# Bias products moved to the layers' seams, an r product moved to another bank, and ScalarE's tables loaded by name

**Trace summary.** How to read it: one execution, slowest core, us unless ns; L and a number is a source line. 1 busy time by engine, 2 the same in 40 slices (tenths; PEclk the granted TensorE clock), 3 DMA queues, 4 the chain that set the end, 5 groups by cost and what they waited for, 6 DMA issues and landing times.

```text
span 978.6 us, 11330 instructions
## 1 busy us (share of the span) xinstructions
PE 931.6 (95%) x3178; PEld 486.3 (50%) x3178; DVE 645.6 (66%) x1281; ACT 459.8 (47%) x752; POOL 104.9 (11%) x87
## 2 busy tenths in 40 slices
PE   7999999999999999998999989899999999889998
PEld 2566656665666656665444633333333333334443
DVE  3555566566656566553544565899999999846665
ACT  3533233331433243331011224888888888785321
POOL 0000000000000000000000001233332424401000
PEclk9999999999999999998999999999999999999999
DMA  9200000000000003000555320000000000032333
GB/s 356 95 1 1 1 1 4 1 1 1 0 3 0 0 1 89 1 1 21 138 145 143 94 65 1 0 1 1 0 1 0 1 0 1 0 88 47 76 86 97
DMA packets 17504, 38.19 MB, mean 39 GB/s; under 512 B 2416, under 2 KB 2672, under 8 KB 16944
## 3 DMA queue, kind: packets, MB, share of 16 engines
q1 hardware_dynamic: 17456, 37.61, 13.9%
HBM read 36.16 MB, written 1.44 MB: 38 GB/s over the span
## 4 chain that ended last, share of the span: by engine, by line
PE 74%; DVE 11%; ACT 8%; issue 6%; DMA 0%; DVEq 0%; SPq 0%; ACTq 0%
PE bank L383 11%; PE bank L391 6%; PE bank L501 6%; PE bank L508 5%; PE bank L375 5%; PE bank L423 3%; PE bank L406 3%; PE bank L405 3%; PE bank L393 3%; PE bank L739 3%; PE bank L364 3%; PE bank L757 3%; PE bank L403 3%; PE bank L632 2%; PE bank L745 2%
## 5 line engine op out<-in xcount | busy, mean ns | idle before, releaser
L925 ACT ACTIVATE feat<-bank 128x512 f32<-128x512 f32 x128 | 75.7, 597 | 178.5 <-PE bank L383 178.3
L383 PE MATMUL bank<-stack,wfeat 128*128 128x512 f32 x256 | 127.5, 603 | 0.7 <-DVE stack L1446 0.7
L1452 DVE TENSOR_TENSOR scores<-bank,consts 128x384 f32<-128x384 f32 x128 | 71.0, 555 | 55.8 <-PE bank L393 53.3
L391 PE MATMUL bank<-feat 128*128 128x256 f32 x256 | 83.8, 409 | 4.7 <-DVE scores L1452 4.7
L1541 DVE SCALAR_TENSOR_TENSOR hh<-bank,gb 128x512 f32<-128x512 f32 x64 | 44.1, 690 | 55.1 <-PE bank L501 54.2
L916 ACT ACTIVATE stack<-bank 64x512 f32<-64x512 f32 x64 | 37.8, 591 | 87.7 <-PE bank L375 87.7
L632 PE MATMUL bank<-wk,wrwkv 128*128 128x512 f32 x128 | 62.8, 613 | 8.3 <-DVE wk L1715 7.0
L391 PEld LDWEIGHTS bank<-feat 128*128 128x128 f32 x256 | 40.4, 189 | 57.4 <-issue 36.8
L501 PE MATMUL bank<-nrm,wmoe 128*128 128x512 f32 (+1 forms) x128 | 67.1, 610 | 0.0
L508 PE MATMUL bank<-hh,wmoe 128*128 128x512 f32 x128 | 64.4, 593 | 0.0
L1458 DVE TENSOR_SCALAR den<-bank 128x4 f32<-128x4 f32 x64 | 10.3, 162 | 81.8 <-PE bank L406 81.8
(11 more groups left out here) (186 smaller groups left out, 1777.0 us busy)
## 6 DMA issues: line engine op xcount, KB each, us to landing
gb<-gates SPq DMA_DIRECT2D x96, 256.0 KB, 4.2
wrwkv<-in_wrwkv_dram SPq DMA_DIRECT2D x1, 3328.0 KB, 18.8
wgu<-in_wgu_dram SPq DMA_DIRECT2D x1, 1088.0 KB, 20.6
x<-in_x_dram SPq DMA_DIRECT2D x4, 256.0 KB, 4.9
wmoe<-in_keys_dram SPq DMA_DIRECT2D x1, 1024.0 KB, 9.5
wmoe<-in_vals_dram SPq DMA_DIRECT2D x1, 1024.0 KB, 11.4
out_dram<-x SPq DMA_DIRECT2D x4, 256.0 KB, 6.5
wdn<-in_wdn_dram SPq DMA_DIRECT2D x1, 576.0 KB, 21.5
```

Of the source, the lines that this page charges most:

```text
L383: pe.matmul(bank[FEAT[f % 2]][:, :], wfeat[:, h, :], stack[:, s, h, :], start=True, stop=True).then_inc(S["feat_done"], 1)
L391: pe.matmul(bank[SC][:, 0:T], fk[:, b * T:b * T + P], fq[:, b * T:(b + 1) * T], start=True, stop=True)
L925: act.activation(feat[:, p % 2, (f // 2) % 2, f % 2, :], bank[FEAT[f % 2]][:, :], ACT.Exp).then_inc(S["feat_exp"], 1)
L1452: dve.tensor_tensor(scores[:, i, :], bank[SC][:, 0:3 * P], causal, ALU.mult).then_inc(S["masked"], 1)
```

**Timings so far.**

| | before |
|---|---|
| device time, median of 3 runs | 980.57 us (976.17 to 984.98) |
| profiled execution | 980.45 us, span 978.6 us |
| TensorE matmuls busy | 931.6 us (95%) |
| VectorE busy | 645.6 us (66%) |
| ScalarE busy | 459.8 us (47%) |
| GpSimd busy | 104.9 us (11%) |
| chain that ended last | PE 74%, DVE 11%, ACT 8%, issue 6% |

**Reference program.**

```python
x = layernorm(x, ln0_w, ln0_b)
for l in range(L):                                   # L = 4
    h = layernorm(x, ln1_w[l], ln1_b[l])
    ...                                              # xk, xv, xr: h mixed with h one token earlier
    k, v, r = xk @ Wk[l].T, xv @ Wv[l].T, sigmoid(xr @ Wr[l].T)
    x = x + (r * wkv(time_decay[l], time_first[l], k, v)) @ Wo[l].T
    h = layernorm(x, ln2_w[l], ln2_b[l])
    ...                                              # xck, xcr, mixed likewise
    x = x + sigmoid(xcr @ Wcr[l].T) * (square(relu(xck @ Wck[l].T)) @ Wcv[l].T)
```

**Patch.** The bias products of layer 0 stay at the seam; those of layers 1 to 3 go into the loop, one layer at the third item of the layer before, and VectorE copies them there one layer at a time. The r product gets its own semaphore, and that of item 1 goes to k's bank (4), before its v product. At the seam the chunks of the last expert group come in another order among the first items. In the tail ScalarE's tables are loaded by name, the relus of the last item's feed-forward stand before and between the first two silus, and four orders change.

```diff
@@ -269,6 +269,7 @@
         ITEMS = L * NG
         BV, BCK, BR, BCR = 0, 1, 5, 6
         LAST = ITEMS - NG
+        BIAS_AT = 2
         LN_SIDE, SIDE, LN_LATE = 0, 7, 5
...
@@ -579,19 +580,20 @@
                 pe.matmul(bank[VAR][:, :], mean, sq1, start=True, stop=True).then_inc(S["var1"], 1)
 
             def kvr(n, i):
-                b, src = ((KCR, xk), (OV, xv), (RCV if n else CEN2, xr))[i]
+                b, src = ((KCR, xk), (OV, xv), ((CEN2, KCR, RCV)[min(n, 2)], xr))[i]
                 pe.wait_ge(S["mixed1"], 3 * n + i + 1)
                 if n == 0 and i == 1:
                     pe.wait_ge(S["ln_logged"], norm_twice(NG - 1))
                 if n == 0 and i == 2:
                     pe.wait_ge(S["bias_taken"], 2)
                 if n == 1 and i == 2:
-                    pe.wait_ge(S["x2_added"], NG + 1)
+                    pe.wait_ge(S["y_done"], 2)
                 if n >= 1:
                     pe.wait_ge(S[("y_done", "x_mid", "r_bounded")[i]], n)
                 if n >= 2 and i != 1:
                     pe.wait_ge(S[("cr_bounded", "", "kv_gated")[i]], n - 1)
-                pe.matmul(bank[b][:, :], wrwkv[:, n // NG, i, :], src, start=True, stop=True).then_inc(S["kvr_done"], 1)
+                pe.matmul(bank[b][:, :], wrwkv[:, n // NG, i, :], src, start=True,
+                          stop=True).then_inc(S["r_done" if i == 2 else "kv_projected"], 1)
...
@@ -606,6 +608,8 @@
                     pe.wait_ge(S["r_bounded"], 1)
                 if n == 1:
                     pe.wait_ge(S["ln_logged"], norm_twice(NG))
+                if n % NG == BIAS_AT and n // NG + 1 < L:
+                    pe.wait_ge(S["bias_taken"], 2 * (n // NG + 2))
                 pe.matmul(bank[CEN2][:, :], center, rs[:, g * G:(g + 1) * G], start=True,
                           stop=True).then_inc(S["centered2"], 1)
...
@@ -616,6 +620,8 @@
 
             def ffn_gate(n):
                 pe.wait_ge(S["mixed2"], 2 * n + 2)
+                if n == 0:
+                    pe.wait_ge(S["r_bounded"], 2)
                 if n == ITEMS - 1:
                     pe.wait_ge(S["ck_relu"], FC * n + 3)
...
@@ -636,6 +642,8 @@
                 pe.wait_ge(S["ck_squared"], 2 * n + j // 2 + 1)
                 if j == 0:
                     pe.wait_ge(S["r_bounded"], min(n + 2, ITEMS))
+                    if n == 0:
+                        pe.wait_ge(S["x2_added"], NG + 1)
                     if n == ITEMS - 1:
                         pe.wait_ge(S["kv_gated"], n)
                 mm = pe.matmul(bank[RCV][:, :], wrwkv[:, n // NG, 9 + j, :], ckr[:, j, :], start=(j == 0),
...
@@ -650,6 +658,10 @@
             def variance_moe1(j, b):
                 variance_group(norm_moe1(j), SIDE1[0], b)
 
+
+            def chunk(c):
+                last_down(c - 2)
+                last_up(c)
 
             center1(0)
             last_up(0)
@@ -660,46 +672,49 @@
             last_up(1)
             last_down(0)
             variance_group(norm_twice(NG - 1), SIDE0[0], OV)
-            biases(1)
             kvr(0, 0)
-            biases(2)
-            biases(3)
+            last_up(2)
             kvr(0, 1)
+            kvr(0, 2)
 
             center1(1)
-            last_up(2)
-            last_down(1)
-            kvr(0, 2)
+            chunk(3)
+            chunk(4)
             variance1(1)
-            for c in range(3, 6):
-                last_up(c)
-                last_down(c - 1)
-            output(0)
-            last_up(6)
+            chunk(5)
+            chunk(6)
             last_down(5)
             kvr(1, 0)
-            for c in range(7, 9):
-                last_up(c)
-                last_down(c - 1)
-            center2(0)
+            last_up(7)
+            chunk(8)
+            last_down(7)
+            output(0)
             last_up(9)
             last_down(8)
+            kvr(1, 2)
+            last_up(10)
+            last_down(9)
+            center2(0)
+            last_up(11)
+            last_down(10)
+            kvr(1, 1)
             variance2(0)
-            kvr(1, 1)
 
             for s in range(2, ITEMS):
                 do(center1, s)
                 if s == 2:
-                    last_up(10)
-                    last_down(9)
-                    last_up(11)
-                    last_down(10)
+                    last_up(12)
+                    last_down(11)
                     variance1(2)
-                    for c in range(12, C0):
+                    for c in range(13, C0):
                         last_up(c)
                         last_down(c - 1)
                     last_down(C0 - 1)
-                do(kvr, s - 1, 2)
+                else:
+                    do(kvr, s - 1, 2)
+                if (s - 1) % NG == BIAS_AT and (s - 1) // NG + 1 < L:
+                    pe.wait_ge(S["normed2"], s - 1)
+                    biases((s - 1) // NG + 1)
                 if s > 2:
                     do(variance1, s)
                 do(ffn_up, s - 2, 0)
...
@@ -765,11 +780,11 @@
             for j in range(FC):
                 ffn_up(A, j)
             ffn_gate(A)
-            ffn_down(A, 0)
-            ffn_down(A, 1)
             pe.wait_ge(S["rgate_in"], 16)
             pe.wait_ge(S["ln_logged"], norm_moe1(1))
             logits(NG + 1, E1, LN_SIDE, 1)
+            ffn_down(A, 0)
+            ffn_down(A, 1)
             output(Z)
             center2(Z)
...
@@ -993,12 +1008,12 @@
                 act.activation(rs1, rs1, ACT.Exp, scale=-0.5).then_inc(S["rstd1"], 1)
 
             def floor_r(n):
-                act.wait_ge(S["kvr_done"], 3 * n + 3)
+                act.wait_ge(S["r_done"], n + 1)
                 if n >= 1:
                     act.wait_ge(S["den2_done"], n)
-                else:
-                    act.wait_ge(S["bias_taken"], 2)
-                act.activation(er, bank[5 if n else 1][:, :], ACT.Relu, bias=bias[:, n // NG, BR:BR + 1]).then_inc(S["r_bounded"], 1)
+                if n % NG == 0:
+                    act.wait_ge(S["bias_taken"], 2 * (n // NG + 1))
+                act.activation(er, bank[(1, 4, 5)[min(n, 2)]][:, :], ACT.Relu, bias=bias[:, n // NG, BR:BR + 1]).then_inc(S["r_bounded"], 1)
 
             def exp_r(n):
...
@@ -1102,7 +1117,6 @@
             square_group(norm_twice(NG - 1), SIDE0, 3)
             log_twice(NG - 1, 3)
             exp_group(norm_twice(NG - 1), SIDE0)
-            ln0_affine(NG - 1)
 
             for s in range(1, ITEMS):
                 do(log_gate, s - 3)
@@ -1116,6 +1130,8 @@
                 do(floor_r, s - 1)
                 do(log_var1, s)
                 do(exp_r, s - 1)
+                if s == 1:
+                    ln0_affine(NG - 1)
                 do(relu, s - 2, 0)
                 do(relu, s - 2, 1)
...
@@ -1151,20 +1167,20 @@
             log_var2(A)
             rstd2(A)
             sigmoid_gate(A - 1)
-            square_moe1(1, LN_SIDE)
             exp_key(Z)
             exp_past(Z)
+            square_moe1(1, LN_SIDE)
             exp_own(Z)
             floor_r(Z)
             log_moe1(1, LN_SIDE)
+            exp_moe1(1)
             exp_r(Z)
-            exp_moe1(1)
             relu(A, 0)
             relu(A, 1)
             square_relu(A, 0)
+            square_tokens(NG + 1, 1)
             log_den(Z)
             invert_den(Z)
-            square_tokens(NG + 1, 1)
             relu(A, 2)
             relu(A, 3)
             floor_gate(A)
@@ -1179,23 +1195,26 @@
             square_moe1(2, SIDE)
             log_moe1(2, SIDE)
             exp_moe1(2)
+            nc.scalar.preload_act_table_set("silu_and_others")
+            relu(Z, 0)
             silu(1, 0)
+            relu(Z, 1)
             silu(1, 1)
-            relu(Z, 0)
-            relu(Z, 1)
             square_relu(Z, 0)
-            square_tokens(NG + 2, 2)
             relu(Z, 2)
             relu(Z, 3)
+            square_tokens(NG + 2, 2)
             floor_gate(Z)
             square_relu(Z, 1)
             square_moe1(3, SIDE)
             silu(1, 2)
+            nc.scalar.preload_act_table_set("natural_log_exp_and_others")
             exp_gate(Z)
             log_gate(Z)
             sigmoid_gate(Z)
             log_moe1(3, SIDE)
             exp_moe1(3)
+            nc.scalar.preload_act_table_set("silu_and_others")
             silu(1, 3)
             silu(1, 4)
             silu(1, 5)
@@ -1300,6 +1321,7 @@
             shift2(A)
             state_den(Z)
             state_num(Z)
+            pool.wait_ge(S["rw_done"], ITEMS)
             add_ffn(A - 1)
             inverse_norms(1)
             shift2(Z)
...
@@ -1579,9 +1601,10 @@
             dve.tensor_scalar(negdec[:, :], expdec[:, :], -1.0, None, ALU.mult).then_inc(S["decay_neg"], 1)
             dve.wait_ge(S["decay_neg"], 1)
 
-            def take_biases(l, to):
+            def take_biases(l):
+                to = l + 1
                 raw = bank[1][:, 0:7 * L].rearrange("p (l i) -> p l i", l=L)
-                dve.wait_ge(S["bias_done"], to)
```

(60 more changed lines are left out.)

**Effect.** Change in run time: -1.5%.

The kernel went from 978.37 us to 966.63 us, medians of four runs each (975.31 to 984.98 before, 966.14 to 967.04 after). By these medians it is 1.2% faster; the ratio on record is 0.985 with a 95% interval of 0.982 to 0.987, 1.5%. The table of before gave 980.57 us, from three runs; the fourth, of 975.31 us, brought its median down. The profiled execution has a span of 965.2 us against 978.6 us.

A forecast was written before the change was run, and what follows sets the result against it. It took TensorE to bound the seam and tail, VectorE and TensorE together pacing between them at some 16.7 us an item; 7 + 2 + 4.5 - 3.5 = 10 us off 980.6 gave 970.5 us, range 962 to 979.

The forecast's parts named there:

- Seam, bias products: At the seam, bias products of layers 1 to 3 move away, so both queues should come forward: 7 us gained.
- leave TensorE's stream: At the seam, bias products of layers 1 to 3 no longer occupy TensorE: 1.62 and 4.40 us, 6.0 us together.
- one slow pair: At the seam, the pair of matmuls behind the bias products took 2.06 us, against about 1.0 us a pair later.
- Seam, second r product: At the seam, this product no longer waits for the experts' last sum; 2 us counted of VectorE's 3.21 us wait.
- Loop: In the item loop, three layers' bias products return ahead of the feed-forward products: about 1.2 us each, 3.5 us lost.
- the strongest way to the other side: VectorE's chain swallows the seam's gain, later insertions cost 3 us each, the tail gives only 2.7 us: about 987 us.
- Tail: After the loop, naming ScalarE's tables removes loads and TensorE's waits: 4.5 us gained, between 2.7 and 6.2 us.
- the forecast's own bound of 6.2 us: Upper limit of the gain at the kernel's end: the 5.1 us of table loads with the relu's idle time.
- six loads within 12 us become two: At the kernel's end, naming the tables leaves two of six ScalarE loads of 1.28 us, 5.1 us less there.

**Why the prediction was right, and which of its terms were off.**

The forecast was 970.5 us, a gain of 10 us from the 980.6 us of before as the sum 7 + 2 + 4.5 - 3.5. Measured were 966.6 us against 978.4 us, 11.7 us by the medians; the span of the profiled executions shrank by 13.4 us. Cut at the same instructions, the seam (from the first to the fourth of the 16 items, beside the last expert chunks) became 11.1 us shorter, the item loop behind it 5.7 us longer, the tail (from the last item to the end) 6.6 us shorter, and the part ahead of the change 1.3 us shorter.

The main cause of the gain is ScalarE's table loads in the tail: with the compiler's loads back alone, the tail took 156.6 us instead of 149.9 us. With the loads named and the tail's old orders back, the part of the tail that has the loads was 5.3 us shorter than before, in one profile, so the names bring 5.3 us by themselves and 6.7 us beside the new orders. The second cause is the bias products of three layers, 14 matmuls of one column each, which left the seam where TensorE had no idle time: put back alone, the seam took 68.7 us instead of 60.7 us, of which the loop gave 5.0 us back in that comparison, 3.1 us net.

Each part acted in the direction that the forecast gave it. That the sum came this near owes something to luck: seam and tail gained 17.8 us where 13.5 us were forecast, and the loop lost 5.7 us where 3.5 us were.

**Seam, bias products: 7 us forecast, 8.0 us measured.** The step that the products "leave TensorE's stream" and the work behind them comes forward was right. Before, three layers took 1.48 and 4.26 us from start to next start, 5.7 us, and behind them the granted clock had a mean of 0.54 and 0.61 in two stretches of 4 us, so that three pairs of matmuls, from 561.86 to 566.64 us, took 4.8 us where they start 0.86 us apart at full clock: another 2.2 us. The forecast counted one slow pair. The two stretches in the kernel before (the third number from the end is the clock) and the matmul that follows the three pairs:

```profile
559.00:563.00 4.00, 4.00 (x18) 3.48 (x19) 2.29 (x7) 1.24 (x2) 0.00 (x0) 0.54 0.00 0
563.00:567.00 4.00, 4.00 (x7) 1.59 (x6) 0.16 (x1) 1.11 (x2) 0.00 (x0) 0.61 0.00 0
...
566.64 1.02 PE L508 MATMUL bank<-hh,wmoe 128*128 128x512 f32 x2
```

**Seam, second r product: 2 us forecast, 2.2 us measured.** With the product put back late, alone, TensorE's idle time of 1.30 us and VectorE's wait of 3.21 us came back, and the seam was 2.17 us longer. The 3.1 us by which the seam is shorter beyond the bias products are this and 0.9 us that are left over. They fall to the new order of chunks and of the engines' lists at the seam, by subtraction: that was not tried alone.

**Loop: 3.5 us loss forecast as three times 1.2 us, 5.7 us measured.** This is the term that was wrong in kind. Two insertions cost 0.9 us each, less than forecast, and the first 3.9 us, because TensorE's clock fell to its lower level there (0.50 of full speed from 612 to 618 us): the step with it took 22.5 us instead of 18.5 us, at a mean granted clock of 0.85. With the insertions one item later, where the clock held, all three cost 2.2 us together. What the forecast had named as the strongest way to the other side, an insertion that slows the matmuls behind it, did happen, at one of three.

**Tail: 4.5 us forecast, 6.6 us measured, outside the forecast's own bound of 6.2 us.** The step that six loads within 12 us become two, and that TensorE's idle times for the norm and the relu go with them, was right. The term was too small because it left out what idle time does behind it. Over the whole tail TensorE was idle for 4.7 us less, close to the 4.5 us forecast, and the same 383 matmuls kept it busy for 2.0 us less, which was in no term and is the clock's part. Before, behind the 1.66 us wait for the norm and its short routing products, three pairs of matmuls took 4.35 us (883.00 to 887.35 us) instead of 2.58 us, with the granted clock at a mean of 0.76 from 882 to 889 us:

```profile
882.00:889.00 7.00, 7.00 (x21) 3.57 (x21) 4.11 (x7) 3.54 (x5) 2.41 (x3) 0.76 0.00 0
...
883.00 1.49 PE L757 MATMUL bank<-hh,wdn 128*128 128x512 f32 x2
...
887.35 1.02 PE L757 MATMUL bank<-hh,wdn 128*128 128x512 f32 x2
```

With the loads named, TensorE has no idle time there and the clock stays at 1.00. The Trainium skill's page "ScalarE: Activation LUTs", section "Table sets: the hidden batching unit", says that one set holds both the exponential and the logarithm; the trace agrees, as three exponentials and two logarithms follow one named load of 1.28 us, where the compiler had put a load ahead of each. The same page's section "What ACT_TABLE_LOAD costs" adds a drain of about 1.38 us to every switch; no such drain is seen here, where the next activation starts 1.29 to 1.30 us after the load's start and the load 0.01 to 0.02 us after the end of the one ahead of it, wherever neither waits for another engine. The measurement decides: a switch costs 1.3 us on ScalarE.

**Ahead of the change: 1.3 us.** They were in no term. That part is the same program, the seam began between 545.1 and 547.5 us in the profiles of seven kernels, and so this share of the 13.4 us is not the change's.

What stays open is what exactly lets the clock fall where the first layer's products were put into the loop. Kernels with these products behind the 2.1 us idle time lost clock there in four profiles of four, but to different extents (steps of 22.46, 20.80, 20.80 and 22.45 us against 18.55 us); without the products there, one of three did.

**What to carry to other kernels.**

Where functions of ScalarE alternate while other engines wait for them, count the table loads in the trace and name one set that holds them all: here six loads of 1.28 us fewer were worth 5.3 to 6.7 us, as the idle time that they caused also cost clock. When small work is moved out of a place where TensorE is the limit, price the place it goes to by its slack and by the idle time ahead of it, not by its duration alone: the same 14 products cost 0.7 us at one item and up to 3.9 us at another. And when several parts move at once, cut the traces at the same instructions: that told the 2.2 us of the r product apart where the timed medians could not.

**What the runs showed of the hardware.**

- TensorE's clock fell in places that the instructions there alone don't fix. The same instructions around the first insertion ran at a mean granted clock of 0.85 in two profiles and 0.92 in two others; an idle time of 2.1 us with no insertion lost clock in one profile of three; an insertion behind 0.34 us of idle time lost it in one (0.91) of eleven; and the same matmuls behind idle times of 1.88 and 0.78 us ran at 1.00 in one profile and, over their stretch, at 0.91 in another. The Trainium skill's page "TensorE: Matmul & The Clock Gate", section "What's actually happening", says that the gate follows how busy the array has been and watches it in a window that runs free of the program. The traces agree in that the fall comes behind idle times or one-column matmuls, and that its extent changes from profile to profile.
- The scatter of a kernel's runs goes with this clock: seven runs of the kernel before took from 979.9 us at a mean granted clock of 0.991 to 984.9 us at 0.986, and four of the kernel with all bias products at the seam from 966.1 us at 0.996 to 970.9 us at 0.991.
- Behind matmuls of one column, 28 of them in a row and 14 shortly ahead, the clock fell with no idle time of TensorE in the records, in both kernels that have them so: 4.40 and 4.60 us for 28, where 14 took 1.62 us, and 2.06 and 2.05 us for the next pair.
- A lower clock for a few us cost 0.7 to 3 us in the stretch where it fell, as much as the parts of the change that were being judged.
